# Tokens beyond an expert's first 128 in blocks of 64, with a two-pass down projection

### Which function is being tuned?

```python
    x = x + _L0_gnn_ref(_layernorm(x, axis=-1), edge_index, ...)
    x = x + _L0_ffn_ref(_layernorm(x, axis=-1)[None], ...)[0]
...
        # _L0_ffn_ref: E = 16, K = 4, NG = 4, TG = 2, H = 1024, I = 512
        logits = xf @ gate_w.T
        scores = jax.nn.sigmoid(logits)
        sfc = scores + gate_bias
...
        _, topk_idx = jax.lax.top_k(masked, K)
        topk_w = jnp.take_along_axis(scores, topk_idx, axis=1)
...
        hg = jnp.einsum('nh,eih->nei', xf, Wg)
        hu = jnp.einsum('nh,eih->nei', xf, Wu)
        act = jax.nn.silu(hg) * hu
        y = jnp.einsum('nei,ne,ehi->nh', act, cw, Wd)
        shared = jax.nn.silu(xf @ Ws_g.T) * (xf @ Ws_u.T) @ Ws_d.T
        return (x + (y + shared).reshape(b, s, h)).astype(hidden_states.dtype)
```

### What was edited?

Tokens of an expert beyond its first 128 now form blocks of up to 64 (`H`), and an expert may have one to five blocks. A block that is not its expert's last runs a body of its own: the rounded part of the activations stands in columns 0 to 63 of the stationary tile and the remainder in columns 64 to 127, so that one matmul with the rounded weights and one with their remainder replace three; the two halves of the result are then added (ScalarE copies the lower half, VectorE adds the upper). Gate and up keep their three passes over 128 columns. Every body evicts its own result at its end, ahead of the last weight piece, where it evicted the result of the block before in its middle. The number of blocks that may occur goes from 27 to 35, GpSimd clears `y_sb` once, and VectorE takes some more small steps for the places of the tokens.

```diff
--- before.py
+++ after.py
 ABSENT = -3.0e37
-MAX_BLOCKS = NODES * TOP // P + EXPERTS - 1
+H = P // 2
+MAX_BLOCKS = EXPERTS + 4 * NODES * TOP // (4 * H + H + 1)
 IDX_COLS = MAX_BLOCKS + 2
...
-                for j in range(max(EXPERTS + 2 * p - 2, EXPERTS), min(EXPERTS + 2 * p, MAX_BLOCKS)):
+                for j in range(max(EXPERTS + 3 * p - 3, EXPERTS), min(EXPERTS + 3 * p, MAX_BLOCKS)):
...
             pool.wait_ge(route_done, 1)
+            put(g.memset(y_sb[:], 0.0))
+            pool.wait_ge(c_set, n_set[0])
...
             act.wait_ge(route_done, 1)
+            act.sem_inc(y_out, 1)
...
-            def evict(n):
-
-                act.wait_ge(y_done, 2 * n + 2)
-                act.wait_ge(y_free, 16 * n + 16)
+            def evict(j):
+
+                act.wait_ge(y_done, 2 * j + 4)
+                act.wait_ge(y_free, 16 * j + 32)
                 a.activation(y_sb[:, 0:512], bank[6][:], ACT.Copy)
                 a.activation(y_sb[:, 512:1024], bank[7][:], ACT.Copy).then_inc(y_out, 1)
+
+            def half_evict(j):
+
+                act.wait_ge(y_done, 2 * j + 4)
+                act.wait_ge(y_free, 16 * j + 32)
+                for o in range(2):
+                    a.activation(y_sb[0:H, 512 * o:512 * o + 512], bank[6 + o][H:P, :], ACT.Copy).then_inc(y_fold, 1)
 
...
-            def body(e, j, last):
-                def load(pieces):
-                    if last:
-                        refill(e, pieces, P_EXP)
+            def half_split(j, half):
+                act.wait_ge(aT_done, 2 * j + half + 1)
+                a.activation(actT[:, 0, 2 * half:2 * half + 2, 0:H],
+                             bank[2 + half][:, 0:256].rearrange("p (c n) -> p c n", c=2)[:, :, 0:H], ACT.Copy).then_inc(aT_hi, 1)
+
+            def half_body(j):
 
                 silu_gate(j, 0)
-                load((0, 1))
-                evict(j)
+                half_split(j, 0)
+                x_next(j, 0)
+                silu_gate(j, 1)
+                x_next(j, 1)
+                half_split(j, 1)
+                half_evict(j)
+
+            def full_body(e, j):
+
+                silu_gate(j, 0)
+                refill(e, (0, 1), P_EXP)
                 aT_split(j, 0)
                 x_next(j, 0)
-                load((2, 3))
+                refill(e, (2, 3), P_EXP)
                 silu_gate(j, 1)
                 x_next(j, 1)
-                load((4, 5))
+                refill(e, (4, 5), P_EXP)
                 aT_split(j, 1)
-                load((6, 7, 8, 9))
-                if last:
-                    act.wait_ge(exp_used, j + 1)
-                    load((10,))
-                    act.wait_ge(y_done, 2 * j + 4)
-                    load((11,))
+                refill(e, (6, 7, 8, 9), P_EXP)
+                act.wait_ge(exp_used, j + 1)
+                refill(e, (10,), P_EXP)
+                evict(j)
+                act.sem_inc(y_fold, 2)
+                refill(e, (11,), P_EXP)
 
...
-                    if c == 3:
-                        evict(j)
...
-                evict(j + 1)
+                evict(j)
...
-                step(v.tensor_scalar(nblk[:, 0], count, float(P), 1.0, ALU.is_gt, ALU.add))
-                step(v.scalar_tensor_tensor(out=nblk[:, 1], in0=count, scalar=float(2 * P), in1=nblk[:, 0],
-                                            op0=ALU.is_gt, op1=ALU.add))
+                step(v.tensor_scalar(nblk[:, 1], count, float(P), 1.0, ALU.is_gt, ALU.add))
+                for n in (P + H, P + 2 * H, P + 3 * H):
+                    step(v.scalar_tensor_tensor(out=nblk[:, 1], in0=count, scalar=float(n), in1=nblk[:, 1],
+                                                op0=ALU.is_gt, op1=ALU.add))
+                step(v.tensor_scalar(nblk[:, 0], nblk[:, 1], float(-P), None, ALU.mult))
...
+                rank_in = bank[5][:, 0:NE]
+                skipped, moved = rt[:, 4], rt[:, 5]
+                wide = [P, T, EXPERTS]
+                step(v.tensor_scalar(skipped, rank_in, float(P + H), None, ALU.is_ge))
+                for n in (P + 2 * H, P + 3 * H):
+                    step(v.scalar_tensor_tensor(out=skipped, in0=rank_in, scalar=float(n), in1=skipped, op0=ALU.is_ge,
+                                                op1=ALU.add))
+                step(v.scalar_tensor_tensor(out=skipped, in0=skipped, scalar=float(H), in1=rank_in, op0=ALU.mult,
+                                            op1=ALU.add))
+                m3 = moved.rearrange("p (t e) -> p t e", t=T)
+                step(v.scalar_tensor_tensor(out=m3, in0=rank_in.rearrange("p (t e) -> p t e", t=T), scalar=float(P),
+                                            in1=nblk[:, 0].unsqueeze(1).to_broadcast(wide), op0=ALU.is_ge, op1=ALU.mult))
+                step(v.tensor_tensor(moved, moved, skipped, ALU.add))
+                step(v.tensor_scalar(nblk[:, 0], first_f[:, 1:EXPERTS + 1], float(P), float(-P), ALU.mult, ALU.add))
+                step(v.tensor_tensor(p3, m3, nblk[:, 0].unsqueeze(1).to_broadcast(wide), ALU.add))
...
+            def half_split(j, half):
+
+                dve.wait_ge(aT_hi, 2 * j + half + 1)
+                at = actT[:, 0, 2 * half:2 * half + 2, :]
+                rest(at[:, :, H:P], bank[2 + half][:, 0:256].rearrange("p (c n) -> p c n", c=2)[:, :, 0:H],
+                     at[:, :, 0:H]).then_inc(aT_lo, 1)
+
+            def half_body(j):
 
                 gated(j, 0)
-                load((0, 1))
+                half_split(j, 0)
+                x_split(j + 1, 0)
+                gated(j, 1)
+                x_split(j + 1, 1)
+                half_split(j, 1)
+                for o in range(2):
+                    at = y_sb[0:H, 512 * o:512 * o + 512]
+                    dve.wait_ge(y_fold, 2 * j + o + 1)
+                    ins = v.tensor_tensor(at, bank[6 + o][0:H, :], at, ALU.add)
+                ins.then_inc(y_out, 1)
+
...
-            def down(e, i):
+            def down(e, i, full):
                 wait_piece(pe, e, C + i)
                 for o in range(2):
                     w = slice(512 * o, 512 * o + 512)
-                    ins = mm3(bank[6 + o][:], actT[:, 0, i, :], actT[:, 1, i, :], hi(P_EXP + C + i)[:, w],
-                              lo(P_EXP + C + i)[:, w], i == 0, i == IC - 1)
+                    w_hi, w_lo = hi(P_EXP + C + i)[:, w], lo(P_EXP + C + i)[:, w]
+                    if full:
+                        ins = mm3(bank[6 + o][:], actT[:, 0, i, :], actT[:, 1, i, :], w_hi, w_lo, i == 0, i == IC - 1)
+                    else:
+                        mm(bank[6 + o][:], actT[:, 0, i, :], w_hi, start=(i == 0), stop=False)
+                        ins = mm(bank[6 + o][:], actT[:, 0, i, :], w_lo, start=False, stop=(i == IC - 1))
                     if i == IC - 1:
                         ins.then_inc(y_done, 1)
                     elif i == IC - 2 and o:
                         ins.then_inc(exp_used, 1)
 
-            def down_first(e, j):
+            def down_first(e, j, full=True):
                 pe.wait_ge(y_out, j + 1)
                 pe.wait_ge(aT_lo, 2 * j + 1)
-                down(e, 0)
-                down(e, 1)
-
-            def down_second(e, j):
+                down(e, 0, full)
+                down(e, 1, full)
+
+            def down_second(e, j, full=True):
                 pe.wait_ge(aT_lo, 2 * j + 2)
-                down(e, 2)
-                down(e, 3)
+                down(e, 2, full)
+                down(e, 3, full)
 
             def body(e, j, last):
                 second_half(e, j, True)
-                down_first(e, j)
+                down_first(e, j, last)
                 first_half(e, j + 1, int(last), lambda: turn(j, 1))
-                down_second(e, j)
+                down_second(e, j, last)
 
             def shared_down(t, c, halves=(0, 1)):
                 if t == 0:
```

More of the change, by code:

```diff
@@ L230, in program @@
         aT_done, aT_hi, aT_lo = sem("aT_done"), sem("aT_hi"), sem("aT_lo")
+        y_fold = sem("y_fold")
         y_done, y_out, y_free = sem("y_done"), sem("y_out"), sem("y_free")
@@ L737, in last_body @@
                 load((2, 3, 4, 5))
-                evict(j + 1)
+                evict(j)
                 load((6, 7))
             with act.Fori(0, EXPERTS - 1) as e:
-                each_block(act, e, lambda j, last: body(e, j, last))
-            each_block(act, EXPERTS - 1, lambda j, last: last_body(j) if last else body(EXPERTS - 1, j, False))
+                each_block(act, e, lambda j, last: full_body(e, j) if last else half_body(j))
+            each_block(act, EXPERTS - 1, lambda j, last: last_body(j) if last else half_body(j))
         @block.vector
@@ L1057, in rows_of_experts @@
                 p3 = place.rearrange("p (t e) -> p t e", t=T)
-                step(v.scalar_tensor_tensor(out=p3, in0=first_f[:, 0:EXPERTS].unsqueeze(1).to_broadcast([P, T, EXPERTS]),
-                                            scalar=float(P), in1=bank[5][:, 0:NE].rearrange("p (t e) -> p t e", t=T),
```

(23 more changed lines are left out.)

### What does the profiler show before the change?

How to read it: one execution, slowest core, us unless ns; L and a number is a source line. 1 busy time by engine, 2 the same in 40 slices (tenths; PEclk the granted TensorE clock), 3 DMA queues, 4 the chain that set the end, 5 groups by cost and what they waited for, 6 DMA issues and landing times.

```text
span 806.3 us, 12877 instructions
## 1 busy us (share of the span) xinstructions
PE 778.2 (97%) x3993; PEld 672.3 (83%) x3994; DVE 571.9 (71%) x899; ACT 444.5 (55%) x685; POOL 208.1 (26%) x241
## 2 busy tenths in 40 slices
PE   3999999999999998699999999999999999999998
PEld 3997899989999886499988888888888888888886
DVE  6866744657777846985354946999999994798467
ACT  4432433356666633523244746888887784687430
POOL 4565454322242220006010100111122110012043
PEclk9999999999999999799999999999999999999999
DMA  6544344413334342329764976999999996799147
GB/s 245 187 132 128 109 131 131 152 61 105 132 130 158 100 137 80 135 74 331 258 222 132 345 305 218 376 412 411 408 392 409 406 403 257 251 396 363 58 150 267
DMA packets 52118, 183.34 MB, mean 227 GB/s; under 512 B 8092, under 2 KB 8364, under 8 KB 51908
## 3 DMA queue, kind: packets, MB, share of 16 engines
q1 hardware_dynamic: 41364, 146.52, 49.6%
q0 software_dynamic: 10720, 36.38, 12.3%
HBM read 168.60 MB, written 20.03 MB: 234 GB/s over the span
## 4 chain that ended last, share of the span: by engine, by line
PE 89%; DVE 5%; DMA 3%; ACT 1%; issue 1%; POOL 1%; POOLq 0%; SPq 0%; DVEq 0%; ACTq 0%
PE bank L1162 27%; PE bank L1163 27%; PE bank L1164 26%; PE bank L1396 2%; PE bank L1265 2%; PE bank L1254 2%; PE bank L1436 1%; PE bank L1169 1%; DMA raw<-y_dram,row_i 1%; DVE res L1148 1%; DMA res<-x 1%; DVE ring L759 1%; DMA raw<-weights 1%; DVE stats L779 0%; POOL raw_more L506 0%
## 5 line engine op out<-in xcount | busy, mean ns | idle before, releaser
L759 DVE TENSOR_TENSOR ring<-raw_more,ring 128x1024 fp32r<-128x1024 f32 x132 | 152.8, 1218 | 8.2 <-ACT ring L699 8.2
L1162 PE MATMUL bank<-ring,xgT 128*128 128x512 f32 x320 | 131.3, 410 | 0.0
L699 ACT ACTIVATE ring<-raw_more 128x1024 fp32r<-128x1024 f32 x124 | 124.7, 1060 | 5.5 <-PE bank L1164 5.1
L1163 PE MATMUL bank<-ring,xgT 128*128 128x512 f32 x320 | 126.7, 396 | 0.0
L1164 PE MATMUL bank<-ring,xgT 128*128 128x512 f32 x320 | 126.3, 395 | 0.0
L1162 PE MATMUL bank<-ring,ring_tail 128*128 128x384 f32 x352 | 120.5, 342 | 0.3 <-DVE dup_junk L839 0.3
L1164 PE MATMUL bank<-ring,ring_tail 128*128 128x384 f32 x352 | 117.8, 335 | 0.0
L1163 PE MATMUL bank<-ring,ring_tail 128*128 128x384 f32 x352 | 117.7, 334 | 0.0
L759 DVE TENSOR_TENSOR ring<-raw,ring 128x1024 fp32r<-128x1024 f32 x84 | 99.5, 1222 | 10.6 <-ACT ring L699 6.2
L759 DVE TENSOR_TENSOR ring_tail<-raw,ring_tail 128x1024 fp32r<-128x1024 f32 x56 | 73.8, 1325 | 21.3 <-ACT ring_tail L519 21.3
L491 POOL DMA_DIRECT2D y_dram<-y_sb x20 | 11.5, 576 | 277.2 <-ACT y_sb L677 277.2
(11 more groups left out here) (213 smaller groups left out, 1450.4 us busy)
## 6 DMA issues: line engine op xcount, KB each, us to landing
raw<-weights SPq DMA_DIRECT2D x140, 512.0 KB, 4.5
raw_more<-weights SPq DMA_DIRECT2D x132, 512.0 KB, 5.9
y_dram<-y_sb POOLq DMA_DIRECT2D x20, 512.0 KB, 6.8
y_dram<-x POOLq DMA_DIRECT2D x11, 512.0 KB, 4.3
res<-x SPq DMA_DIRECT2D x3, 512.0 KB, 4.2
xn_dram<-rows POOLq DMA_DIRECT2D x3, 512.0 KB, 2.9
out<-res SPq DMA_DIRECT2D x6, 256.0 KB, 3.9
mask_dram<-edge_w,edge_at POOLq DMA_INDIRECT x48
```

Of the source, the lines that this page charges most:

```text
L699: a.activation(hi(dst + k), raw_of(r), ACT.Copy).then_inc(hi_done, 1)
L759: return v.tensor_tensor(dst, src, f32(high), ALU.subtract)
L1162: mm(ps, l_hi, r_hi, start=start, stop=False)
L1163: mm(ps, l_hi, r_lo, start=False, stop=False)
```

### How fast was the old version?

| | before |
|---|---|
| median of 3 runs | 807.9 us (807.85 to 807.92) |
| profiled execution, its own time | 807.93 us |
| its span | 806.3 us |
| TensorE matmul busy | 778.2 us, 97% of the span, 3993 instructions |
| VectorE busy | 571.9 us, 71% |
| ScalarE busy | 444.5 us, 55% |
| GpSimd busy | 208.1 us, 26% |
| chain of waits, by engine | PE 89%, DVE 5%, DMA 3% |

### Faster or slower?

Run time went up by 0.97%.

| | before | after |
|---|---|---|
| median | 807.91 us (807.85 to 809.24, 4 runs) | 815.93 us (815.52 to 816.21, 4 runs) |
| profiled execution, its own time | 807.93 us | 815.52 us |
| its span | 806.3 us | 813.9 us |
| TensorE matmul busy | 778.2 us, 97% | 774.9 us, 95% |
| chain of waits: PE, DVE, ACT, DVEq | 89%, 5%, 1%, 0% | 81%, 7%, 3%, 3% |

The ratio after to before is 1.0097, 95% interval 1.0085 to 1.0109: slower by 1%.

A forecast was written before the change was run, and what follows sets the result against it. The prediction took TensorE to bound the part with the experts, at 18.1 us a block. Its terms gave 807.9 - 7.6 (four blocks of 64) + 1 (eviction ahead of the last weight piece) = 801.3 us, range 798.5 to 818.

The forecast's parts named there:

- Number of blocks: Experts' part: 20 blocks before, four beyond the 16 experts; four experts hold 129 to 256 tokens, none has three blocks.
- the case that one of them needs two blocks of 64: An expert above 192 tokens takes two remainder blocks instead of one: 16.2 us more, 817.5 us; chance 0.3.
- Gain of a block of 64: Down projection drops its third pass, 8 matmuls: 1.9 us less on the path, 7.6 us for four blocks.
- Work beside TensorE: Longer routing steps, clearing of y_sb and 4 MB more of fill run beside TensorE and cost nothing visible.
- The eviction ahead of the last piece: Two copies, about 1 us, before the last weight piece's rounding: 0 to 0.2 us in some 12 blocks, 1 us in all.

### Why was the prediction wrong?

The main cause: the change puts the two copies of the eviction ahead of the rounding of the last weight piece on ScalarE, at each of the twelve places where one loading block follows another, and everything behind that piece on VectorE comes 0.97 us later or more. The remainder of the activations that TensorE's next down projection reads stands last in that chain and had a slack of 0.12 us. TensorE stops, and the twelve blocks grow from 18.1 us to 19.1 to 19.7 us, 13.9 us in all. The four blocks of 64 tokens gave back 7.5 us, so the change came out slower. With the two neighbours swapped on ScalarE alone, the changed kernel took 800.8 us instead of 815.9; with that order put into the kernel before, which has no block of 64, it took 823.0 us instead of 808.3.

Step by step:

- Number of blocks. The forecast had 20 blocks before, with four experts of 129 to 256 tokens, and gave 0.3 to the case that one of them needs two blocks of 64 (817.5 us). It did not happen: the profile after still has 320 first passes of gate and up, 16 a block, and 8 half-height copies, two for each of four blocks of 64. That the 815.9 us measured lie near the 817.5 us of that case is chance. The time came in another way.
- Gain of a block of 64. Forecast 1.9 us each, 7.6 us in all. With the copies behind the last weight piece in both, the kernel with blocks of 128 took 808.2 us and the one with blocks of 64 took 800.8 us, 7.4 us less, and the blocks went from 18.1 to 16.3 us. This held.
- Work beside TensorE. The longer routing, the clearing of `y_sb` and the further fill were taken to cost nothing. The transposes of the first expert's block began at 403.3 us after and 403.1 us before, so this held within 0.2 us.
- The eviction ahead of the last piece. This is the step that failed, and only in its size. The forecast named the mechanism (the last piece is rounded 1 us later, and the remainder for the next down projection follows it), the place and the number of blocks, and put 0 to 0.2 us on each, 1 us in all. It measured 1.0 to 1.5 us on each, 13.9 us in all. The 1 us of delay was read rightly from the copies; the slack that was to absorb it was assumed and not read. The profile before has it in three steps of the timeline. The multiplication of the gate on VectorE starts 3.12 us after ScalarE begins the last piece, though the piece's two operations take 1.06 and about 1.2 us. The time between is VectorE's queue walking over the branch to the next expert, which begins only when its wait for the last piece is over. The remainder then ends 0.36 us ahead of the matmul that reads it, of which 0.24 us is what TensorE needs to start on it. A delay of 0.97 us had 0.12 us to go into. Two small terms made up for this: the first copy starts 0.08 us later behind the block's end than the rounding did, and the matmul behind a stop takes 0.10 us longer, so that a block lost 0.97 + 0.08 - 0.12 + 0.10 = 1.03 us.
- Smaller losses, which the forecast did not have. At the branch to the next expert VectorE reads two block numbers, and in some passes the second read took up to 0.93 us in place of 0.30; those blocks lost up to 1.5 us. One block of 64 behind a loading block lost 0.4 us. In the last body TensorE stopped once for 0.9 us, also ahead of a down projection, and that stop stayed with the copies swapped. With blocks of 128 and each body's own eviction behind the last piece the same stop was 0.55 us, and the kernel before has none. The eviction and the sums of the block before it now come ahead of the shared expert's remainders there; no run moved them alone, so this cause is not shown. Together: 13.9 + 0.4 + 0.9 - 7.5 = 7.7 us against 8.0 us measured.

That the stop is for this remainder, and not for the result's banks or the store, was shown by moving one 1.2 us remainder of a weight behind it on VectorE, with ScalarE's order as in the change: 801.7 us. That the size follows the delay was shown with only one copy ahead: blocks of 18.65 to 18.70 us and 808.0 us.

The Trainium skill's page "Perfetto Trace Analysis", section "Optimization Strategy", says to look for the gaps on the engine in question and to find which instruction posts the semaphore that it waits for. The trace bears this out: one row of waits, 12 of them and 10.1 us, led to the remainder. The same section says that a gap which keeps repeating can mean too few buffers. The gap here repeated twelve times, and it went away with two instructions swapped and no buffer added (800.8 us).

### What carries over to other kernels?

Before an instruction is put ahead of another on an engine with time to spare, follow what hangs on the one behind to the place where the bounding engine reads it, and take the slack there from the timeline: end of the producer, start of the reader, less the time that the reader needs to wake. Busy shares do not show it; ScalarE was busy 55% and VectorE 71% of the span, and the slack was 0.12 us. Where a slack was not read, the forecast should count the delay in full, once for every pass.

A loop's control steps are part of such a chain when the wait ahead of them ends late: work that is not needed soon goes behind the result that is.

### What did the runs show of the hardware?

In the changed kernel, from the start of VectorE's last weight remainder in a pass to the start of the next pass's gate went 2.0 to 2.6 us behind a loading block (581.88 to 584.40 in one pass, 601.55 to 603.58 in the next), though the remainder takes 1.23 us. The queue's control instructions, two reads of a block number among them, ran one behind another in between, from 581.97 to 584.36 in the first of these passes, right behind the start of the remainder, which had waited for ScalarE's rounding (581.85). On ScalarE the same steps made no gap: its queue read the two numbers at 580.4 and 581.0 while the engine was still busy with a copy and a rounding (580.31 to 581.85), and its next operation started at 581.80, as the rounding ended.

The second read of a block number on VectorE's queue took 300 to 320 ns in the kernel before, and 301 to 933 ns, median 362, in the changed kernel. Where both copies stood ahead of the last piece, with blocks of 128 or of 64 or with the remainder moved, its longest was 0.87 to 0.93 us; with one copy ahead or none it was 0.32 to 0.33 us. Why it is slow in some passes was not tried and stays open.

The Trainium skill's page "DMA: Bandwidth & Descriptors", section "Latency and other measured facts", puts the floor of a `tensor_load` at about 600 ns. The trace differs: in the kernel before, VectorE's second read of a register from `blk_i`, TENSOR_LOAD in the profile, took 0.300 us at least and 0.304 us in the median, and ScalarE's 0.276 and 0.278 us.
